# New orders of work for all four engines in a two-layer vision transformer block

## The diff under test

All four lists are replaced by others with the same steps. The TensorE list also names other banks. No step is changed. In the middle of the lists the new TensorE order repeats with other banks in each image. The lists are cut here to the first images, one stretch of the middle and the last images.

```diff
 
 ORDER = {
     "pe": """
-tok@0 x1T@1 qk1@0 qk1@7 s1@56 s1@34 v1@2 tok@1 qk1@0 s1@56 s1@12 s1@34 s1@56 x1T@7 ctx@0 qk1@7 qk1@1 ctx@2 ctx@3 s1@45 s1@67
-v1@0 wo@2 tok@3 qk1@2 s1@45 x2T@3 qk@0 qk@1 s1@67 qk@0 qk@5 qk@4 qk@3 s1@12 s1@67 x1T@0 ctx@5 ms@4 ms ms qk1@3 rstd@4 qk1@2
-rstd@1 rstd@0 rstd@3 ctx@6 ctx@7 s1@01 s1@34 v2@5 v1@6 wo@7 tok@5 rstd@7 v2@6 qk1@0 v2@1 rstd@2 v2@3 s1@67 s2@45 x2T@1 s2@23
-s2@45 s2@67 qk@0 qk@1 s1@23 s2@45 s2@01 qk@6 qk@7 qk@4 nmT@5 qk@6 st@01 st@23 st@45 st@01 st@23 st@45 sm@7 sm s1@01 s1@23
...
-st@01 sm@2 sm s1@01 s1@45 x1T@3 sm ctx@6 ms@7 ms ms gT@3 qk1@0 o2@1 o2@2 rstd@7 qk1@1 gb@0 rstd@5 rstd@4 rstd@7 gb@3 ctx@2
-ctx@5 o2@0 s1@67 s1@34 gb@2 v2@5 v1@0 wo@5 tok@2 rstd@0 v2@5 qk1@1 v2@0 rstd@7 v2@6 s1@45 s2@23 proj@0 x2T@7 s2@23 s2@45
-s2@01 qk@6 qk@7 s1@23 s2@45 s2@01 qk@6 qk@7 qk@4 nmT@5 qk@6 st@01 st@23 st@45 st@01 st@23 st@45 sm@7 sm s1@01 s1@23 x1T@4 sm
-ctx@5 ms@6 ms ms gT@4 qk1@0 o2@1 o2@7 rstd@6 qk1@4 gb@7 rstd@3 rstd@2 rstd@6 gb@1 ctx@0 ctx@3 o2@7 s1@56 s1@12 gb@0 v2@3
...
-rstd@3 v2@0 qk1@5 v2@6 rstd@7 v2@4 s1@01 s2@23 proj@6 x2T@7 s2@23 s2@01 s2@45 qk@6 qk@7 s1@23 s2@01 s2@45 qk@6 qk@7 qk@0
-nmT@1 qk@2 st@01 st@34 st@56 st@01 st@34 st@56 sm@7 sm s1@01 s1@34 sm ctx@2 ms@5 ms ms gT@6 o2@0 o2@1 rstd@0 gb@7 rstd@6
-rstd@5 rstd@1 gb@3 ctx@4 ctx@0 o2@6 gb@7 v2@5 wo@4 rstd@6 v2@7 v2@0 rstd@7 v2@1 s2@23 proj@4 x2T@0 s2@56 s2@12 s2@34 qk@7
-qk@0 s2@12 s2@67 qk@0 qk@5 qk@4 nmT@3 qk@2 st@01 st@67 st@34 st@01 st@56 st@34 sm@7 sm sm ms@0 ms ms gT@1 o2@6 o2@7 rstd@0
-gb@1 rstd@2 rstd@3 rstd@4 gb@5 o2@6 gb@7 v2@0 rstd@1 v2@2 v2@3 rstd@4 v2@5 s2@67 proj@0 s2@12 s2@34 s2@56 s2@01 s2@23 nmT@7
-st@01 st@23 st@01 st@67 st@45 st@23 sm@0 sm sm gT@1 o2@7 o2@6 gb@7 gb@5 o2@4 gb@3 proj@0
+tok@0 x1T@1 qk1@0 qk1@7 s1@56 s1@34 v1@2 tok@1 qk1@0 s1@12 s1@56 s1@34 s1@01 x1T@7 ctx@2 qk1@7 qk1@6 ctx@5 ctx@3 s1@01 s1@45
+v1@7 wo@2 tok@3 qk1@7 s1@01 x2T@2 qk@7 qk@6 s1@45 qk@7 qk@6 qk@7 qk@3 s1@45 s1@01 x1T@2 ms@3 ms ms ctx@6 qk1@7 rstd@5 rstd@4
+rstd@3 qk1@2 rstd@0 ctx@1 ctx@5 s1@34 s1@67 v2@1 v1@5 wo@0 v2@1 tok@5 rstd@0 v2@3 qk1@4 v2@6 rstd@7 s2@01 s1@23 x2T@5 s2@01
+s2@23 s2@67 qk@4 qk@5 s1@01 s2@23 s2@67 qk@4 qk@5 qk@2 nmT@3 qk@4 st@67 st@01 st@23 st@56 st@01 st@23 sm@7 s1@56 s1@01 x1T@4
+sm sm ms@2 ms ms ctx@3 gT@6 o2@5 o2@4 qk1@7 rstd@6 gb@5 rstd@2 rstd@0 qk1@1 gb@6 rstd@4 ctx@7 ctx@2 o2@0 s1@56 s1@23 gb@7
+v2@4 v1@0 wo@7 v2@4 tok@0 rstd@7 v2@5 qk1@6 v2@7 rstd@5 s2@34 s1@12 proj@0 x2T@7 s2@12 s2@34 s2@56 qk@0 qk@7 s1@12 s2@34
+s2@56 qk@0 qk@7 qk@0 nmT@3 qk@4 st@56 st@23 st@01 st@56 st@23 st@01 sm@7 s1@56 s1@23 x1T@4 sm sm ms@0 ms ms ctx@1 gT@6 o2@5
+o2@4 qk1@0 rstd@7 gb@6 rstd@5 rstd@2 qk1@3 gb@7 rstd@4 ctx@0 ctx@5 o2@2 s1@01 s1@67 gb@5 v2@4 v1@2 wo@5 v2@4 tok@2 rstd@5
...
+qk@1 st@23 st@45 st@67 st@23 st@45 st@67 sm@0 s1@23 s1@45 sm sm ms@1 ms ms ctx@6 gT@7 o2@2 o2@3 rstd@7 gb@0 rstd@1 rstd@2
+gb@4 rstd@5 ctx@3 ctx@7 o2@1 gb@0 v2@6 wo@7 v2@5 rstd@6 v2@7 v2@0 rstd@7 s2@12 proj@3 x2T@4 s2@56 s2@01 s2@23 qk@7 qk@4
+s2@01 s2@23 qk@7 qk@6 qk@7 nmT@0 qk@1 st@23 st@45 st@67 st@23 st@45 st@67 sm@0 sm sm ms@1 ms ms gT@2 o2@3 o2@0 rstd@7 gb@6
+rstd@5 rstd@4 gb@1 rstd@0 o2@2 gb@3 v2@7 v2@1 rstd@2 v2@0 v2@6 rstd@7 s2@01 proj@5 s2@67 s2@34 s2@01 s2@56 s2@23 nmT@7 st@01
+st@23 st@45 st@67 st@01 st@23 sm@4 sm sm gT@5 o2@6 o2@7 gb@0 gb@1 o2@2 gb@3 proj@7
 """,
     "dve": """
-fold prep tok prep prep prep x1T prep prep qk1 prep fold s1 s1 qk1 tok s1 qk1 s1 ctx s1 s1 ctx x1T ctx qk1 cl cl cl fold s1
-s1 wo qk1 tok s1 qk1 x2T s1 ctx s1 s1 ctx x1T var ctx qk1 rstd rstd rstd rstd cl cl cl fold s1 s1 wo qk1 rstd tok rstd s1 s2
-qk1 x2T s2 s2 s2 s1 s2 s2 nm gl nmT ctx gate gate gate s1 s1 ctx x1T gs var ctx qk1 rstd rstd on rstd rstd cl on cl cl fold
...
-rstd cl on cl cl on wo rstd rstd s2 proj x2T s2 s2 s2 s2 s2 nm gl nmT gate gate gate gs var rstd rstd on rstd rstd on on
-rstd rstd s2 proj s2 s2 s2 s2 s2 nm gl nmT gate gate gate gs on on on proj
+fold prep tok prep prep prep x1T prep prep prep qk1 fold s1 s1 qk1 tok s1 qk1 s1 ctx s1 s1 ctx x1T ctx qk1 cl cl cl fold s1
+s1 wo qk1 tok s1 qk1 x2T s1 ctx s1 s1 ctx x1T var ctx rstd qk1 rstd rstd cl cl cl rstd fold s1 s1 wo qk1 rstd tok s1 s2 qk1
+rstd x2T s2 s2 s2 s1 s2 s2 nm nmT gl gate gate gate ctx s1 s1 ctx x1T gs var ctx rstd qk1 rstd rstd on cl cl on cl rstd on
+fold s1 s1 wo qk1 rstd tok s1 s2 qk1 rstd proj x2T s2 s2 s2 s1 s2 s2 nm nmT gl gate gate gate ctx s1 s1 ctx x1T gs var ctx
...
+on s1 s1 wo qk1 rstd s1 s2 qk1 rstd proj x2T s2 s2 s2 s1 s2 s2 nm nmT gl gate gate gate ctx s1 s1 ctx gs var ctx rstd rstd
+rstd on cl cl on cl rstd on wo rstd s2 rstd proj x2T s2 s2 s2 s2 s2 nm nmT gl gate gate gate gs var rstd rstd rstd on on
+rstd on rstd s2 rstd proj s2 s2 s2 s2 s2 nm nmT gl gate gate gate gs on on on proj
 """,
     "act": """
-prep nx1 prep x1T qk1 prep qk1 prep prep prep s1 v1 s1 qk1 s1 nx1 s1 x1T s1 s1 qk1 ctx ctx ctx qk1 s1 v1 s1 nx2 qk1 s1 x2T
-nx1 qk qk s1 qk qk qk qk x1T s1 var var s1 qk1 ctx ctx bh ctx qk1 bh v2 s1 v1 s1 v2 nx2 v2 qk1 bh bh v2 s1 bh x2T nx1 bh qk
-qk s1 qk qk qk gate e2 e2 e2 e2 e2 e2 qk x1T s1 var var s1 qk1 oS ctx oS ctx bh ctx qk1 oh oh oS bh v2 oh s1 v1 s1 v2 nx2 v2
...
-ctx oS ctx bh ctx oh oh oS bh v2 oh v2 nx2 v2 bh bh v2 bh x2T bh qk qk qk qk qk gate e2 e2 e2 e2 e2 e2 qk var var oS oS bh
-oh oh oS bh v2 oh v2 v2 bh bh v2 bh bh gate e2 e2 e2 e2 e2 e2 oS oS oh oh oS oh
+prep nx1 x1T prep qk1 prep qk1 prep prep prep v1 s1 s1 qk1 s1 nx1 s1 x1T s1 s1 ctx qk1 ctx ctx qk1 v1 s1 s1 nx2 qk1 s1 x2T
+nx1 qk qk qk s1 qk qk qk x1T s1 var var s1 ctx qk1 ctx bh ctx qk1 v2 bh v1 s1 s1 bh v2 v2 nx2 qk1 bh v2 s1 x2T bh bh nx1 qk
+qk qk s1 qk qk gate e2 e2 e2 e2 e2 qk e2 x1T s1 var var s1 oS ctx qk1 oS ctx bh ctx qk1 oh oS oh oh v2 bh v1 s1 s1 bh v2 v2
...
+ctx oS ctx bh ctx oh oS oh oh v2 bh bh v2 v2 nx2 bh v2 x2T bh bh qk qk qk qk qk gate e2 e2 e2 e2 e2 qk e2 var var oS oS bh
+oh oS oh oh v2 bh bh v2 v2 bh v2 bh bh gate e2 e2 e2 e2 e2 e2 oS oS oh oS oh oh
 """,
     "pool": """
-root1 nx1l prep prep h1b prep root1 nx1l prep h1b root2 nx2l root1 h2b nx1l sq sq sq sq sq sq bias bias bl bias h1b root2
-bias bias bl nx2l bl bl root1 bias bl bl h2b mgx nx1l sq sq sq sq sq sq bias bias bl ol ol bias ol h1b root2 bias bias bl
-nx2l bl bl root1 bias bl bl h2b mgx nx1l sq sq sq sq sq sq bias bias bl ol ol bias ol h1b root2 bias bias bl nx2l bl bl
...
-bias bias bl ol ol bias ol root2 bias bias bl nx2l bl bl bias bl bl h2b mgx sq sq sq sq sq sq bias bias bl ol ol bias ol
-bias bias bl bl bl bias bl bl mgx ol ol ol
+root1 nx1l prep prep h1b prep root1 prep nx1l h1b root2 nx2l root1 h2b sq sq sq nx1l sq sq sq bias bias bias bl h1b bias
+root2 bias bl nx2l bl bl root1 bias bl bl h2b sq sq mgx sq nx1l sq sq sq bias bias bias ol ol ol bl h1b bias root2 bias bl
+nx2l bl bl root1 bias bl bl h2b sq sq mgx sq nx1l sq sq sq bias bias bias ol ol ol bl h1b bias root2 bias bl nx2l bl bl
...
+bl h2b sq sq mgx sq nx1l sq sq sq bias bias bias ol ol ol bl h1b bias root2 bias bl nx2l bl bl bias bl bl h2b sq sq mgx sq
+sq sq sq bias bias bias ol ol ol bl bias root2 bias bl nx2l bl bl bias bl bl h2b sq sq mgx sq sq sq sq bias bias bias ol ol
+ol bl bias bias bl bl bl bias bl bl mgx ol ol ol
 """,
```

More of the change, by code:

```diff
@@ L161 @@
[L161 to L165, removed]
@@ L166 @@
-st@01 st@23 st@45 st@01 st@23 st@45 sm@7 sm s1@01 s1@23 x1T@4 sm ctx@5 ms@6 ms ms gT@4 qk1@0 o2@1 o2@7 rstd@6 qk1@4 gb@7
-rstd@3 rstd@2 rstd@6 gb@1 ctx@0 ctx@3 o2@7 s1@56 s1@12 gb@0 v2@3 v1@7 wo@3 tok@0 rstd@3 v2@5 qk1@4 v2@7 rstd@6 v2@5 s1@23
-s2@01 proj@7 x2T@6 s2@01 s2@23 s2@45 qk@7 qk@6 s1@01 s2@23 s2@45 qk@7 qk@6 qk@2 nmT@7 qk@3 st@45 st@67 st@01 st@45 st@67
-st@01 sm@2 sm s1@01 s1@45 x1T@3 sm ctx@6 ms@7 ms ms gT@3 qk1@0 o2@1 o2@2 rstd@7 qk1@1 gb@0 rstd@5 rstd@4 rstd@7 gb@3 ctx@2
-ctx@5 o2@0 s1@67 s1@34 gb@2 v2@5 v1@0 wo@5 tok@2 rstd@0 v2@5 qk1@1 v2@0 rstd@7 v2@6 s1@45 s2@23 proj@0 x2T@7 s2@23 s2@45
@@ L171 @@
-s2@01 qk@6 qk@7 s1@23 s2@45 s2@01 qk@6 qk@7 qk@4 nmT@5 qk@6 st@01 st@23 st@45 st@01 st@23 st@45 sm@7 sm s1@01 s1@23 x1T@4 sm
-ctx@5 ms@6 ms ms gT@4 qk1@0 o2@1 o2@7 rstd@6 qk1@4 gb@7 rstd@3 rstd@2 rstd@6 gb@1 ctx@0 ctx@3 o2@7 s1@56 s1@12 gb@0 v2@3
-v1@7 wo@3 tok@0 rstd@3 v2@5 qk1@4 v2@7 rstd@6 v2@5 s1@23 s2@01 proj@7 x2T@6 s2@01 s2@23 s2@45 qk@7 qk@6 s1@01 s2@23 s2@45
-qk@7 qk@6 qk@2 nmT@7 qk@3 st@45 st@67 st@01 st@45 st@67 st@01 sm@2 sm s1@01 s1@45 x1T@3 sm ctx@6 ms@7 ms ms gT@3 qk1@0 o2@1
-o2@2 rstd@7 qk1@1 gb@0 rstd@5 rstd@4 rstd@7 gb@3 ctx@2 ctx@5 o2@0 s1@67 s1@34 gb@2 v2@5 v1@0 wo@5 tok@2 rstd@0 v2@5 qk1@1
@@ new lines @@
+v2@4 v1@0 wo@7 v2@4 tok@0 rstd@7 v2@5 qk1@6 v2@7 rstd@5 s2@34 s1@12 proj@0 x2T@7 s2@12 s2@34 s2@56 qk@0 qk@7 s1@12 s2@34
+s2@56 qk@0 qk@7 qk@0 nmT@3 qk@4 st@56 st@23 st@01 st@56 st@23 st@01 sm@7 s1@56 s1@23 x1T@4 sm sm ms@0 ms ms ctx@1 gT@6 o2@5
+o2@4 qk1@0 rstd@7 gb@6 rstd@5 rstd@2 qk1@3 gb@7 rstd@4 ctx@0 ctx@5 o2@2 s1@01 s1@67 gb@5 v2@4 v1@2 wo@5 v2@4 tok@2 rstd@5
+v2@0 qk1@1 v2@0 rstd@7 s2@56 s1@34 proj@2 x2T@0 s2@34 s2@12 s2@56 qk@7 qk@0 s1@34 s2@12 s2@56 qk@7 qk@0 qk@7 nmT@1 qk@2
```

(50 more changed lines are left out.)

51 lines of the change are left out of this document (25 added, 26 removed).

## The computation

```python
h = _L0_tok_ref(x, ...)
h = h + _L0_attn_ref(_layernorm(h, axis=-1), ...)
h = h + _L0_ffn_ref(_layernorm(h, axis=-1), ...)
return h
...
q = _layernorm(q, q_norm_w, q_norm_b)
k = _layernorm(k, k_norm_w, k_norm_b)
attn = jax.nn.softmax(jnp.einsum('bhqd,bhkd->bhqk', q * scale, k), axis=-1)
o = jnp.einsum('bhqk,bhkd->bhqd', attn, v)
...
o = (masked_gates[..., None] * o).reshape(B, N, H * HD)
return o @ proj_w + proj_b
```

## The kernel as it stood

| what | us |
|---|---|
| median of 3 runs | 744.41 |
| lowest of them | 741.84 |
| profiled execution, own time | 742.57 |
| its span on the slowest core | 740.8 |
| busy TensorE matmul (PE) | 694.0 (94%) |
| busy VectorE (DVE) | 562.3 (76%) |
| busy ScalarE (ACT) | 543.3 (73%) |
| busy GpSimd (POOL) | 416.7 (56%) |

### One profiled run, no edit

The page is one execution under the profiler, slowest core; times in us unless marked ns, Lnnn a source line. Parts: engine busy times, 40 slices in busy tenths (PEclk is TensorE's granted clock), DMA queues, the critical chain, the costliest instruction groups (busy, mean ns, idle before and its releaser), DMA issues.

```text
span 740.8 us, 25087 instructions; the slowest of 8 cores (737.1 to 740.8 us)
## 1 busy us (share of the span) xinstructions
PE 694.0 (94%) x9824; PEld 587.8 (79%) x9824; DVE 562.3 (76%) x1484; ACT 543.3 (73%) x1621; POOL 416.7 (56%) x546
## 2 busy tenths in 40 slices
...
## 3 DMA queue, kind: packets, MB, share of 16 engines
...
## 4 chain that ended last, share of the span: by engine, by line
PE 83%; DVE 5%; ACT 5%; DMA 2%; POOL 2%; issue 1%; SPq 1%; POOLq 0%; DVEq 0%; ACTq 0%
PE banks L696 81%; DMA pT<-in_wk 2%; PE banks L742 2%; ACT p L1059 1%; DVE wqk_mean L1201 1%; DVE nmax L1264 1%; DVE nmax L1362 1%; SPq L557 1%; PE banks L926 1%; POOL oT L687 1%; POOL qkn L668 1%; POOL sq L662 0%; ACT parts L1015 0%; DVE rsumT L1385 0%; DVE pT L1205 0%
## 5 line engine op out<-in xcount | busy, mean ns | idle before, releaser
L1059 ACT ACTIVATE p<-banks,nmax 99x197 f32<-99x197 f32 x384 | 158.6, 438 | 18.6 <-DVE nmax L1264 18.2
L1264 DVE TENSOR_REDUCE nmax<-banks 99x4 f32<-99x788 f32 x96 | 91.9, 974 | 74.1 <-PE banks L696 73.8
L668 POOL TENSOR_TENSOR qkn<-qkn,ln_b 128x396 f32<-128x396 f32 x96 | 80.5, 852 | 106.3 <-DVE qkn L1356 106.3
L696 PE MATMUL banks<-qkb 64*99 64x197 f16 x2304 | 129.2, 249 | 2.4 <-POOL qkb L673 1.2
L696 PEld LDWEIGHTS banks<-qkb 64*99 64x99 f16 x2304 | 107.1, 123 | 12.0 <-issue 6.1
L673 POOL TENSOR_TENSOR qkb<-qkn,qkb 128x396 f16<-128x396 f32 x96 | 89.2, 937 | 36.5 <-ACT qkb L1079 36.4
L696 PE MATMUL banks<-x2T,wqkc 128*128 128x198 f16 (+1 forms) x960 | 91.7, 251 | 1.9 <-DVE x2T L1299 1.9
L1362 DVE TENSOR_REDUCE nmax<-banks 99x4 f32<-99x788 f32 x96 | 89.0, 971 | 0.9 <-PE banks L696 0.9
L696 PEld LDWEIGHTS banks<-x2T,wqkc 128*128 128x128 f16 (+1 forms) x960 | 82.2, 98 | 6.6 <-issue 2.2
L1117 ACT ACTIVATE pT<-banks 99x788 f32<-99x788 f32 x96 | 71.1, 838 | 20.8 <-PE banks L696 20.5
L1059 ACT ACTIVATION_READ_ACCUMULATOR p<-banks,nmax 99x1 f32 x384 | 84.3, 220 | 0.0
...
(10 more groups left out here) (160 smaller groups left out, 1469.1 us busy)
## 6 DMA issues: line engine op xcount, KB each, us to landing
...
```

The source lines that it names most:

```text
L668: nc.gpsimd.tensor_tensor(normed, normed, ln_b[:].unsqueeze(2).to_broadcast([128, 2, TP]), op=ALU.add).then_inc(s_qkb.up(), 1)
L696: return nc.tensor.matmul(o, l, r, start=first, stop=last)
L1059: last = nc.scalar.activation(p1[0:TC, h, c, :], o[0:TC, j, c * T:c * T + T], ACT.Exp, bias=nmax1[:, c, h:h + 1], accum_out=sum1[:, c, h:h ...
L1264: V.tensor_reduce(nmax1[:, :, 2 * n:2 * n + 2].rearrange("p c h -> p h c"), pair(img, "s1", n)[0:TC, :, 0:2 * T].rearrange("p h (c q) -> p ...
```

## A guess before measuring

TensorE's own work was taken to bound the steady images. From about 743 us before, the repeating part counted 0 and ramp and tail about 1 us won, giving 742 us, range 735 to 748.

## On the chip

Change in run time: -0.28%.

The changed kernel takes 741.32 us (median of 12 runs, lowest 740.07); the kernel before, run beside it, 743.73 us (lowest 741.84). The ratio is 0.9972, 95% interval 0.9959 to 0.9984: about 2.1 us faster, clear of the measurement's uncertainty and far inside 2%. Four of the changed kernel's 12 runs and two of the other's took over 760 us in a slower state of the chip; the medians count them and the ratios don't, so a ratio is not quite that of its two medians.

What follows compares the result with a forecast made beforehand.

Steps and rivals of the forecast that it cites:

- TensorE bounds the middle: Steady images, twelve or more of sixteen: TensorE's own work sets the 41.46 us period, busy 88.00 us from 236 to 324.
- No permutation can bring the period much below 41.5 us, as no idle time of TensorE is left to fill; the middle is worth 0, give or take 3 us: Repeating part: TensorE is full, so reordering gains 0, give or take 3 us for other changes between matmul kinds.
- Distances in TensorE's list: ms to rstd, qk1, wo to x2T: New TensorE order: most distances that matter equal or longer, only last rstd one v2 nearer its s2; no new wait expected.
- The ramp and the tail win about 1 us: Outside the first 60 us and the middle: TensorE idles 19.6 us in all; a new order wins about 1 us.
- A wait of 1.2 us might open in every period: Steady periods, strongest way to the other side: 1.2 us over 13 periods adds 15 us, giving 758 us; no separate chance given.

Runs made afterwards that it cites:

- a variant of the kernel after with the same start: The kernel after with v2 put back behind tok in TensorE's list in 13 images: first proj at 146.88 us, median 740.01 us, ratio to before 0.9969.

## Looking back

### Why the forecast of 742 us held, and where its reasoning failed

The main cause of the measured 2.1 us is a shorter period of the middle: 41.23 us per image instead of 41.45, 2.42 us over eleven images, because three waits of TensorE for PSUM banks went away. Two of them are shown by runs. With one `gb` moved ahead of the fourth `rstd` in the kernel before, the period fell by 0.084 us; with VectorE's `on` moved ahead of two `s1`, by 0.098 us; with both, to 41.26 us, and that kernel took 741.21 us, 0.9976 of before (interval 0.9966 to 0.9985), about what the whole change gave. A rival was that matmuls of other shapes now stand next to each other. Two runs speak against it: the move of `on` left TensorE's list as it was, and with `v2` put back behind `tok` in the kernel after, the period stayed 41.23 us. The third wait, of `wo` for the bank of `v2`, 0.03 us, was read from the trace only.

- *TensorE bounds the middle.* Right, in both kernels, at a granted clock of 1.00: each wait of TensorE that was taken away shortened the period by its own length.
- *No permutation can bring the period much below 41.5 us, as no idle time of TensorE is left to fill; the middle is worth 0, give or take 3 us.* The time held (the middle's 2.42 us lies within the 3 us), but the reason was false, and this is the step that failed. 88.00 busy of 88.00 us was taken as proof that TensorE never waits. Matmuls of 0.25 us each start every 0.08 us, so their modelled ends cover a gap of 0.1 us. The Trainium skill, Perfetto Trace Analysis, section Tensor Engine Instruction (MATMUL, LD_WEIGHTS), states that the profiler estimates the end of a TensorE instruction from its size and the SBUF delay and does not observe it. The trace agrees, since both kernels read fully busy at 41.45 and 41.23 us. The three waits could be seen in the trace of before: weight loads that begin 0.05 us after the last read of their bank.
- *Distances in TensorE's list: ms to rstd, qk1, wo to x2T.* They were the wrong ones to look at. None of them appears among the steps whose time differs, apart from the trades at changes of shape. The distance between two users of one bank, which the digits in the list give directly, was not looked at. The same page of the Trainium skill, section Matmuls, advises rotating independent groups of matmuls through different banks, so that ScalarE or VectorE can empty one while the next group runs. The run with `gb` moved agrees: a bank used again with four steps in between cost 0.08 us per image, and with five in between nothing.
- *The ramp and the tail win about 1 us.* They lost 1.2 us in the profiled executions: 2.58 lost at the start, 1.42 won at the end. The start differs between executions: a variant of the kernel after with the same start lost 1.66 us there. The end's gain was not tested; 0.78 us of it lies where the kernel before has one more wait for a bank. The start's loss is one exchange in GpSimd's list, a 4.03 us memset put ahead of the normalisation that image 1's transposes wait for. Put back in after, it moved the first `proj` from 147.80 to 145.18 us; put so in before, it cost 2.79 us there and 0.23% of the time (interval 0.08 to 0.37%). In the timed runs putting it back gained nothing clear: 739.98 us, 0.9965 of before, within the interval of the whole change. The forecast looked at TensorE's idle sums behind 60 us and set the first 60 us aside as held by the weights' preparation; the memset runs from 56.64 to 60.67 us in the kernel after.
- *A wait of 1.2 us might open in every period.* None did.

So the sum, -1 us, came out near the measured -2.1 us by luck: the middle's -2.4 us and the end's -1.4 us were offset by the start's +2.6 us, -1.3 us together in one execution each, and two of these terms had been put at nothing or at a gain.
